# Score operand and value product of a linear-attention layer in seven block products instead of eight

### What does this kernel compute?

```python
# x: (32, 2048, 1024); D = 1024, chunks C = 32, mask[c, k] = decay ** (c - k) for c >= k, else 0
xn = layernorm(x)
Q, K, V = xn @ W_q.T, xn @ W_k.T, xn @ W_v.T
S = einsum('bncd,bnkd->bnck', Qc, Kc) * mask          # per chunk of 32 tokens
O = einsum('bnck,bnkd->bncd', S, Vc)
x = x + (sigmoid(xn @ W_g.T) * O) @ W_o.T + xn
h = gelu(layernorm(x) @ ternary(W1).T + b1)           # 1024 -> 4096
x = x + h @ ternary(W2).T + b2                        # 4096 -> 1024
```

### Which lines change?

The 2x2 block scheme of seven products now also computes the score operand and the value product. Blocks are 256 tokens by 512 features of xn and 512 by 512 of the weights. A sub-block has four groups G (two of the score operand, with 256-column matmuls; two of the value product, with 512-column ones), each of seven products P that accumulate in four banks, with partial results copied to SBUF by ScalarE (`near`) and added by VectorE (`far`). xn's four operand sums (`xsum`) and the weights' sums (`weight_sum`) are new VectorE work. To make room xn and the weight staging have fewer buffers, the result xmo lies over the x buffer, and the load of x for two sub-blocks on follows the store of the same chunk. Squares, folds and unit work move to other places; the two clamp passes of the ternary rounding on VectorE become one Sign on ScalarE. The statistics of the first FFN block come from 8 accumulating matmuls for each row in place of a fold and one matmul.

```diff
+            def hm(P, G):
+                i, s = divmod(G, 4)
+                bank = {2: pb[2], 3: pb[3], 5: pb[3]}.get(P, pb[G % 2])
...
+                elif P == 2:
+                    if s >= 1:
+                        e.wait_ge(s_b11, G)
...
+                elif P == 5:
+                    if s >= 1:
+                        e.wait_ge(s_b12, G)
...
+                elif P == 6:
+                    e.wait_ge(s_n1, G + 1)
+                elif P == 3:
+                    e.wait_ge(s_n5, G + 1)
+                elif P == 7:
+                    e.wait_ge(s_nU, G + 1)
+                else:
+                    e.wait_ge(s_b22, G + 1)
+                first = P in (1, 2, 5)
+                if s < 2:
+                    for j in (0, 1):
+                        for kc in range(4):
+                            mm = e.matmul(bank[:, j * HALF:(j + 1) * HALF],
+                                          wa7[:, OP[P], kc, (2 * s + j) * 128:(2 * s + j + 1) * 128], xq(P, kc, 0, HALF),
+                                          start=(first and j == 0 and kc == 0), stop=(kc == 3), skip_group_check=True)
+                else:
+                    for kc in range(4):
+                        mm = e.matmul(bank[:], xq(P, kc, (s - 2) * 128, 128), wv7[:, OP[P], kc, :],
+                                      start=(first and kc == 0), stop=(kc == 3), skip_group_check=True)
+                mm.then_inc(s_m[P], 1)
...
             for i in range(nsub):
-                xn = xns[i % 2]
-                e.wait_ge(s_xn, i + 1)
-                for do in range(DC):
...
-                    for kc in range(DC):
-                        mm = e.matmul(pb[do % 4][:], wa[:, kc, do * 128:(do + 1) * 128], xn[:, kc, :],
...
+                for s in range(4):
+                    G = 4 * i + s
+                    hm(1, G)
+                    if s:
+                        hm(7, G - 1)
+                    hm(5, G)
+                    hm(2, G)
+                    if s:
+                        hm(4, G - 1)
+                    hm(6, G)
+                    hm(3, G)
+                    if i == nsub - 1 and s == 0:
+                        fstats(0, 0)
+                hm(7, G)
...
         def sync(e):
                 for c in range(4):
                     e.wait_ge(s_res, 8 * i + 2 * c + 2)
-                    if i + 2 < nsub:
-                        load_x(i + 2, c)
-                e.dma_start(cols(xmid, i), xmo[:]).then_inc(s_xm, 16)
+                    e.dma_start(chunk_cols(xmid, i, c), xmo[i % 2][:, 2 * c:2 * c + 2, 0:SUB]).then_inc(s_xm[c], 16)
...
+                    if i + 2 < nsub and c >= 1:
+                        e.wait_ge(s_xm[c - 1], 16 * (i + 1))
+                        load_x(i + 2, c - 1)
...
         def vector(e):
+            def far(G, which):
+                P, s_copy, bank, t, s_done = {"11": (2, s_n1, pb[2], t11, s_b11), "12": (3, s_nU, pb[3], t12, s_b12),
+                                              "22": (7, s_n5, pb[G % 2], t22, s_b22)}[which]
+                e.wait_ge(s_m[P], G + 1)
+                e.wait_ge(s_copy, G + 1)
+                e.tensor_tensor(quad(G, which), like(G, bank), like(G, t), ALU.add).then_inc(s_done, 1)
...
+                for s in range(4):
+                    G = 4 * i + s
+                    if s >= 1:
+                        far(G - 1, "22")
+                    if s == 0:
+                        xadd(i, 0)
+                        xadd(i, 1)
+                    if s == 1:
+                        xadd(i, 3)
+                    if s == 2 and len(tq) > 0:
+                        ternary(tq[0])
+                    if s == 3 and nxt:
+                        fold_in(i + 1, 0, 2)
...
+                    far(G, "11")
+                    if s == 0:
+                        xadd(i, 2)
+                    if s == 2 and nxt:
+                        fold_in(i + 1, 0, 0)
+                        fold_in(i + 1, 0, 1)
+                    if s == 3 and len(tq) > 1:
+                        ternary(tq[1])
...
+                    far(G, "12")
+                far(G, "22")
```

More of the change, by code:

```diff
@@ L97, in build_core_program @@
         s_wqk = [sem(f"s_wqk{c}") for c in range(4)]
-        s_stg = [sem(f"s_stg{j}") for j in range(3)]
-        s_wst = [sem("s_wst0"), sem("s_wst1")]
-        s_xm = sem("s_xm")
+        s_stg = [sem(f"s_stg{j}") for j in range(2)]
+        s_wst = sem("s_wst")
+        s_xm = [sem(f"s_xm{c}") for c in range(4)]
         s_amm = sem("s_amm")
         s_aev = sem("s_aev")
-        s_p = sem("s_p")
-        s_v = sem("s_v")
+        s_m = {p: sem(f"s_mp{p}") for p in range(1, 8)}
+        s_n1 = sem("s_n1")
+        s_n5 = sem("s_n5")
+        s_nU = sem("s_nU")
+        s_b11 = sem("s_b11")
+        s_b12 = sem("s_b12")
+        s_b22 = sem("s_b22")
+        s_b21 = sem("s_b21")
+        s_xs = sem("s_xs")
+        s_aT = {p: sem(f"s_aT{p}") for p in (4, 5, 6, 7)}
+        s_vT = {p: sem(f"s_vT{p}") for p in (4, 5, 6, 7)}
         s_g = sem("s_g")
-        s_pe = sem("s_pe")
-        s_ve = sem("s_ve")
         s_ge = sem("s_ge")
@@ L225, in build_core_program @@
[L225 to L234, removed]
@@ L244, in build_core_program @@
[L244 to L249, removed]
+        WV, ST, TT, WA, XF0, FO, RR = 0, 28, 54, 60, 88, 104, 112
@@ new lines, in build_core_program @@
+        rows_r = at("rows_r", [128, SUB], BF16, (SM + 2) * KB)
+        foldb = [at(f"foldb{k}", [128, SUB], BF16, (SM + 3 + k) * KB) for k in (0, 1)]
+        wur = [at(f"wur{j}", [128, 7, 4, 128], FP8, WV * KB + 3584 * j) for j in range(RING)]
+        xr = [at("xr0", [128, 2, BLK], BF16, SM * KB), at("xr1", [128, 2, BLK], BF16, WV * KB + 3584 * RING)]
+        h21 = [at("h21_0", [128, SUB], BF16, WV * KB + 3584 * RING + 4 * KB), at("h21_1", [128, SUB], BF16, (SM + 4) * KB)]
+        mean = [at("mean0", [128, SUB], F32, (ST + 2) * KB), at("mean1", [128, SUB], F32, (XF0 + 14) * KB)]
@@ new lines, in build_core_program, with xq @@
+        xop = at("xop", [128, 7, 4, SUB], F16, WA * KB)
+        hop = at("hop", [128, 8, 7, SUB], BF16, XS * KB)
+        acc = at("acc", [128, DC, BLK], F32, WO * KB)
+        A_BLOCK = {(0, 0): 0, (1, 0): 1, (1, 1): 2, (0, 1): 3}
+        hb = [pb[0], pb[2], pb[3], pb[1]]
+        def xq(P, kc, lo, n):
+            if P == 1:
+                return xn[:, kc, lo:lo + n]
+            if P == 2:
+                return xn[:, 4 + kc, lo:lo + n]
+            if P == 4:
+                return xn[:, 4 + kc, HALF + lo:HALF + lo + n]
+            return xs[:, {5: 0, 6: 1, 3: 2, 7: 3}[P], kc, lo:lo + n]
@@ L251, in flat, with quad, like @@
+        def quad(G, which):
+            s = G % 4
+            t = 0 if which in ("11", "12") else 1
+            d = 0 if which in ("11", "21") else 1
+            if s < 2:
+                return qs[:, 4 * d + 2 * s:4 * d + 2 * s + 2, t * HALF:(t + 1) * HALF]
+            return vs[:, 2 * t + s - 2, d * SUB:(d + 1) * SUB]
+        def like(G, t):
+            return bass.AP(t, 0, [[SUB, 128], [HALF, 2], [1, HALF]]) if G % 4 < 2 else t[:]
         def flat(t):
@@ L362, in load_xr @@
                             [[T, 128], [4 * 128 * T, 2], [1, BLK]])).then_inc(s_xr[m % 2], 16)
-            e.wait_ge(s_xm, 16 * nsub)
+            for c in range(4):
+                e.wait_ge(s_xm[c], 16 * nsub)
             for b in range(nblk):
@@ L690, in means @@
                     e.wait_ge(s_fcen, 8 * (j - 1) + 4 * t + 4)
-                if n == 0:
-                    for w in (0, 1):
-                        e.wait_ge(s_wst[w], 16 * (NUNIT // 2))
+                if n == 1:
+                    for c in range(4):
+                        e.wait_ge(s_xm[c], 16 * (nsub - 1))
                 bm = psm if j == 0 else fc
@@ L755, in scalar @@
-                if len(tq) > 1:
-                    round_unit(tq[1])
-                if len(aq) > 2:
-                    abs_sum(aq[2])
-                for do in range(DC):
-                    e.wait_ge(s_v, 8 * i + do + 1)
-                    e.copy(vs[:, do // 2, (do % 2) * 512:(do % 2 + 1) * 512], pb[do % 4][:]).then_inc(s_ve, 1)
+                last = i == nsub - 1
+                for s in range(4):
+                    G = 4 * i + s
+                    near(G, "1")
+                    if s in (1, 2) and len(aq) > s - 1:
+                        abs_sum(aq[s - 1])
+                    if s == 1 and len(tq) > 0:
+                        round_unit(tq[0])
+                    if s == 2 and tq and nxt:
+                        squares1(i + 1, (0,))
+                    if s == 3 and len(tq) > 1:
+                        sign_unit(tq[1])
+                    if s == 3 and not tq and nxt:
+                        squares1(i + 1, (1,))
+                    if last and s == 1:
+                        means(0, 0)
+                    if last and s == 2:
+                        rows_ln(0, 0)
+                    if last and s == 3:
+                        fsquares(0, 1, (0,))
```

(140 more changed lines are left out.)

575 lines of the change are left out of this document (297 added, 278 removed).

### What did one profiled run look like?

How to read it: one execution, slowest core, us unless ns; L and a number is a source line. 1 busy time by engine, 2 the same in 40 slices (tenths; PEclk the granted TensorE clock), 3 DMA queues, 4 the chain that set the end, 5 groups by cost and what they waited for, 6 DMA issues and landing times.

```text
span 2616.0 us, 41242 instructions; the slowest of 8 cores (2611.7 to 2616.0 us)
## 1 busy us (share of the span) xinstructions
PE 2552.3 (98%) x12486; PEld 1170.8 (45%) x12486; DVE 1662.1 (64%) x2284; ACT 1259.1 (48%) x1811; POOL 81.6 (3%) x123
## 2 busy tenths in 40 slices
PE   5999999999999999999999999999999999999998
PEld 2444444444444444444444444444444444444443
DVE  2555456777777775657657657657667667657544
ACT  2355554544445443553553653653653653653542
POOL 1000000000000000000000000000000000000000
PEclk8999999999999999999999999999999999999999
DMA  9555544554555413224324324324423423423322
GB/s 181 132 188 178 172 150 127 160 145 141 144 157 163 135 45 102 93 92 141 115 98 136 121 94 139 124 93 133 129 93 126 137 90 120 146 86 121 117 86 93
DMA packets 108420, 329.96 MB, mean 126 GB/s; under 512 B 8626, under 2 KB 25266, under 8 KB 100018
## 3 DMA queue, kind: packets, MB, share of 16 engines
q1 hardware_dynamic: 80706, 235.06, 28.3%
q0 software_dynamic: 27504, 92.28, 12.8%
HBM read 272.78 MB, written 65.01 MB: 129 GB/s over the span
## 4 chain that ended last, share of the span: by engine, by line
PE 90%; issue 3%; DVE 2%; ACT 2%; DMA 1%; DVEq 0%; POOL 0%; ACTq 0%; POOLq 0%
PE pb L594 25%; PE pv L563 12%; PE pb L521 8%; PE pb L458 8%; PE pb L493 8%; PE psm L563 8%; PE stsq L563 8%; PE pb L469 8%; DMA prep<-wk_n 1%; PE pv L508 1%; PE pv L480 1%; PE pb L424 1%; DVE acc L1219 1%; ACT t L845 0%; DVE xop L1037 0%
## 5 line engine op out<-in xcount | busy, mean ns | idle before, releaser
L594 PE MATMUL pb<-hop,wur 128*128 128x512 bf16 x3584 | 790.4, 379 | 16.3 <-DVE acc L1219 16.3
L594 PEld LDWEIGHTS pb<-hop,wur 128*128 128x128 fp8e4 x3584 | 349.9, 98 | 444.0 <-issue 29.6
L563 PE MATMUL pv<-xop,wur 128*128 128x512 f16 x1536 | 386.2, 379 | 1.1 <-DVE t L1158 0.2
L563 PE MATMUL psm<-xop,wur 128*128 128x512 f16 x1024 | 262.6, 379 | 1.3 <-ACT t L873 1.1
L563 PE MATMUL stsq<-xop,wur 128*128 128x512 f16 x1024 | 262.8, 379 | 0.0
L493 PE MATMUL pb<-xns,wgs 128*128 128x512 bf16 x1024 | 240.9, 381 | 0.0
L563 PEld LDWEIGHTS pv<-xop,wur 128*128 128x128 fp8e4 x1536 | 146.2, 97 | 189.1 <-issue 21.1
L458 PE MATMUL pb<-xns,wa 128*128 128x512 bf16 x1024 | 225.3, 381 | 1.8 <-ACT wa L733 0.9
L521 PE MATMUL pb<-qs,wos 128*128 128x512 bf16 x1024 | 226.4, 379 | 0.2 <-DVE qs L1115 0.2
L469 PE MATMUL pb<-wvs,xns 128*128 128x512 bf16 x1024 | 223.6, 379 | 0.0
L1181 DVE TENSOR_TENSOR hop<-hop,h 128x512 bf16<-128x512 bf16 x128 | 54.4, 425 | 220.4 <-ACT h L816 220.4
(11 more groups left out here) (126 smaller groups left out, 2905.8 us busy)
## 6 DMA issues: line engine op xcount, KB each, us to landing
wur<-wq SPq DMA_DIRECT2D x256, 448.0 KB, 3.6
stg<-wu_t SPq DMA_DIRECT2D x64, 1024.0 KB, 5.5
xf<-x_t SPq DMA_DIRECT2D x64, 512.0 KB, 4.4
out_t<-acc POOLq DMA_DIRECT2D x31, 1024.0 KB, 6.7
xmid<-xmo SPq DMA_DIRECT2D x16, 1024.0 KB, 10.0
xr<-xmid POOLq DMA_DIRECT2D x32, 512.0 KB, 6.2
wq<-wt POOLq DMA_DIRECT2D x32, 448.0 KB, 5.6
xb<-xmid POOLq DMA_DIRECT2D x7, 2048.0 KB, 21.1
```

The lines of the kernel that those rows point to most:

```text
L563: mm = e.matmul(bank[:], w[:, OP[P], kc, :], xop[:, OP[P], kc, :], start=(P in (1, 2, 5) and kc == 0), stop=(kc == 3), skip_group_check=True)
L594: mm = e.matmul(bank[:], wur[unit_2(q, k // 4) % RING][:, OP[P], k % 4, :], hop[:, k, OP[P], :], start=(P in (1, 2, 5) and k == 0), stop=( ...
```

### How fast was the old version?

| what | us |
|---|---|
| median of 3 runs | 2616.99 (2616.81 to 2618.05) |
| the profiled execution's own time | 2617.63 |
| span of its slowest core | 2616.0 |
| TensorE busy | 2552.3 (98%) |
| VectorE busy | 1662.1 (64%) |
| ScalarE busy | 1259.1 (48%) |
| share of TensorE in the chain of work that ended last | 90% |

### Did it help?

Run time stayed within half a per cent, up by 0.32%.

The change made the kernel slower by 0.3%: 2626.37 us median against 2616.9, ratio 1.0032, 95% interval 1.002 to 1.0044. Some executions of every kernel, before and after, were disturbed on one die; the ratios leave them out, and medians over all executions are told only where they are not moved by them.

A forecast was written before the change was run, and what follows sets the result against it. TensorE was taken to bound the kernel where the change acts. 2617 - 50 (products) + 10 (stalls) + 6 (statistics matmuls) - 5 (idle that goes) + 1 (weight sums) = 2579 us, range 2562 to 2602.

The forecast's parts named there:

- The products' gain: Score operand and value product: one block product in eight goes, 24.9 us against 28.0, 3.1 per sub-block, 50 over sixteen.
- short stalls, 0.6 us per sub-block, 10 in all: Third group of a sub-block: VectorE's queue holds over 6 us of work against about 6.2 per group, so TensorE stalls briefly.
- VectorE's load: VectorE's work per sub-block goes from 44.6 to about 49 us of 56.5, still below TensorE.
- the weight sums: Sums of the weights before the first sub-block, costing about 1 us.
- The strongest way to the other side: Late x loads or the crowded VectorE queue stall each of 64 groups by 1 us: 2633 us; slower given 0.08.
- Plus 6 for 32 statistics matmuls: Last sub-block: its statistics take 32 full matmuls for 4, adding 6 us.
- minus 5 for a wait that goes: Last sub-block: the 4.7 us that TensorE idles there goes, counted as 5 us saved.

### Why was the prediction wrong?

2579 us was forecast, 2626 measured; the forecast was of a gain of 38 us, and it came out as a loss of 9.

The main cause is waiting that the change brought into the first half, the attention in 16 sub-blocks of 512 tokens (counted from 0). TensorE's idle time there rose from 8.1 to 50.0 us, and what it lost while it worked at half its clock (1.2 GHz) from 2.7 to 10.1 (means over the cores); with 6 us of added statistics matmuls that gave back the 47 us saved in the products and the 11 us saved in the second half. It is shown by taking waits away: with unit stores that read a tile standing still (so that the second half works with other weights) and four groups of instructions moved in the queues, the same number of products and additions took 2589.98 us, ratio 0.989 to the kernel before; idle time fell to 23.3 us and the loss at half clock to 2.8.

**The products' gain was right.** Forecast: 256-column matmuls at 0.113 us each, a sub-block of 56.5 us, 50 us saved. Measured: 56 of them in 6.11 us, 0.109 each, 56.46 us for an undisturbed sub-block, one in which TensorE never waits (59.42 before), 47.4 saved. The Trainium skill ("TensorE: Matmul & The Clock Gate", "Wait — 56ns, not 53.3ns?") puts a matmul at its columns over 2.4 GHz plus 2.5 ns; an estimate from it for 256 columns is 109.2 ns, and the trace agrees.

**The step that failed was "short stalls, 0.6 us per sub-block, 10 in all".** The slowest core lost 46.0 us more to idle time than before and 10.0 more at half clock while working, 56.0 for the term that was set at 10. The forecast looked for stalls only in how much work VectorE has, and placed them in the third of a sub-block's four groups of products; TensorE's waits for VectorE's additions in the value product, where that group is, came to 1.2 us in all. VectorE's load came out a little under the forecast: 46.50 us in 60, so about 47 in a sub-block that rounds, where about 49 was expected. Most of the stalls came not from the load but from who stands behind whom. A sub-block that rounds took 60.6 us: 1.0 of it went with the store's wait, another 1.2 with the order of VectorE's sums, and 1.9 over the undisturbed 56.5 stayed, 1.3 of it in short waits for VectorE that no run took away. Four things were missed:

- The weight staging lost its second tile. ScalarE now writes Sign into the one that is left and first waits for the store of the unit before, with the copies out of PSUM behind it in its queue. TensorE waited 7.6 us for such copies on the slowest core. With stores that read another tile alone, the rounding sub-blocks fell from 60.6 to 59.6 us and became alike on all cores. When the sums before such a store were moved to a later place, they rose to 65.3.
- The four sums of a fourth unit, with x additions behind them, stood before the first addition out of PSUM of the next sub-block: 1.76 us of TensorE, eight times, 14.4 us in all with one longer. This wait can be had only together with the first: moving those sums alone made the kernel slower.
- In sub-blocks 2 and 3 a unit's load stood behind the last result store and the x loads, and ScalarE waited for it: 64.2 and 62.1 us for 56.5, with 12.0 us of idle TensorE on the slowest core. Issuing it earlier brought 62.3 and 58.4; the x loads themselves are also late in sub-block 2.
- In the first sub-block VectorE made the value weights' sums (four of 1.2 us) and two x additions before the first addition that TensorE needed, a wait of 5.05 us, and the start came 1.6 us later, where the forecast had about 1 for the weight sums; spreading them brought the sub-block from 63.7 to 59.0, together with the clock that had fallen after it. In the last, 3.3 us went to waiting for gate evictions behind row statistics and their table loads, and TensorE then worked 5.5 us at half clock; with the statistics behind the evictions it fell from 68.3 to 63.8.

**The clock was left out.** The forecast counted a stall at its own length. After the 6.75 us stall in sub-block 2 TensorE worked 5.5 us at half clock, which cost about another 2.7.

**The second half was left out.** The forecast gave no term for the moved folds, normalizations and last sum; the trace of the kernel before had shown 16.3 us of waiting there. The kernel before with these moves alone took 2605.53 us. That they brought the result nearer to the forecast was luck: without them the miss would be 11 us larger. These moves hid more than half of the loss in the first half.

**The strongest way to the other side was near in size, and only half right in its cause.** It had 1 us of stall in each of 64 groups, by late x loads or a crowded VectorE, and 2633 us. The stalls were about that large, but on the slowest core 19.6 us of them were for ScalarE's copies and 30.0 for VectorE's additions and gate products, and they sat in about a dozen sub-blocks rather than in all: with no late load or store, sub-blocks 1 and 4 ran at 56.8 and 56.6 us although they sum |w| of seven and six units.

**The ends were too low by little.** Plus 6 for 32 statistics matmuls and minus 5 for a wait that goes: sub-block 14 did fall, from 66.9 to 58.2, and sub-block 15 rose from 58.9 to 68.3, where the 6.1 us of matmuls, the stall above and the half clock behind it outweigh the products' gain.

### What carries over to other kernels?

When a change gives up a buffer to make room, ask which engine now waits for the transfer that frees it, and what else stands in that engine's queue: here a store of about 5 us, waited for by ScalarE, stopped TensorE for 1 us in each sub-block that rounds, while ScalarE was busy 36 us of 60. A busy share below that of the bottleneck says nothing of such waits; they must be read from the order of each queue, group by group, with the price of a clock that can fall after a stall added. And when a change comes with moves elsewhere, run those alone: a gain in one place had hidden half of the loss in another.

### What was not expected of the hardware?

- The clock can double the price of stalls. With one unit's sums moved to a later place in VectorE's queue, idle time rose by 16 us (50.0 to 65.9), and the loss at half clock while TensorE worked by 16 too (10.1 to 26.0). It does not go by the length of one stall: in the last sub-block two of 2.06 and 1.28 us were followed by 5.5 us of work at half clock.
- The landing time of one kind of store varies enough to set a kernel's scatter: 5.1 us was the median of the 448 KB unit stores on the changed kernel's slowest core, 3.8 the shortest and 7.7 the longest, and the rounding sub-blocks 7 to 13 of different cores ran from 59.5 to 63.4 us until Sign no longer waited for it.
- Between matmuls of 256 columns the weight loads (98 ns each) stayed hidden: 0.109 us each, half of a 512-column one at 0.218.
